# One rotation of five PSUM banks for both feed-forward products, and another order of emptying and scaling

**Trace summary.** How to read it: one execution, slowest core, us unless ns; L and a number is a source line. 1 busy time by engine, 2 the same in 40 slices (tenths; PEclk the granted TensorE clock), 3 DMA queues, 4 the chain that set the end, 5 groups by cost and what they waited for, 6 DMA issues and landing times.

```text
span 1732.3 us, 26788 instructions; the slowest of 8 cores (1723.0 to 1732.3 us)
## 1 busy us (share of the span) xinstructions
PE 1567.3 (90%) x9106; PEld 728.2 (42%) x9106; DVE 1071.3 (62%) x1545; ACT 860.9 (50%) x1256; POOL 107.9 (6%) x191
## 2 busy tenths in 40 slices
PE   2699899998999999999854889999999999999997
PEld 1344444444444444444421334444444444444443
DVE  3777740345565565656565666767667675766756
ACT  1466654755555555545440255554555555455442
POOL 3102000000000000000000001010100100000000
PEclk9899999999999999999987989999999999999999
DMA  9999146111223243322477392121211211132323
GB/s 149 171 191 200 60 159 127 47 48 39 70 71 89 71 110 90 74 68 68 91 122 163 85 154 56 37 61 34 54 42 31 59 49 46 37 110 78 122 94 134
DMA packets 100563, 154.18 MB, mean 89 GB/s; under 512 B 46816, under 2 KB 58512, under 8 KB 97232
## 3 DMA queue, kind: packets, MB, share of 16 engines
q0 software_dynamic: 34096, 63.85, 20.7%
q1 hardware_dynamic: 66336, 88.62, 18.1%
HBM read 123.91 MB, written 52.43 MB: 102 GB/s over the span
## 4 chain that ended last, share of the span: by engine, by line
PE 66%; DVE 11%; DMA 8%; issue 5%; DVEq 5%; ACT 3%; SPq 1%; POOL 0%; ACTq 0%; POOLq 0%
PE ps L551 18%; PE ps L375 11%; PE ps L576 7%; PE ps L477 6%; PE ps L467 5%; DMA AR<-x_in 4%; PE ps L581 4%; PE ps L294 3%; DMA AR<-scT 3%; PE ps L387 2%; PE ps L416 2%; DVEq L973 2%; DVE WA L850 2%; PE ps L425 2%; PE ps L453 2%
## 5 line engine op out<-in xcount | busy, mean ns | idle before, releaser
L697 ACT ACTIVATE AR<-ps 128x1024 bf16<-128x1024 f32 (+2 forms) x192 | 181.6, 974 | 118.0 <-PE ps L387 117.5
L551 PE MATMUL ps<-WA,WB 128*128 128x512 bf16 x1024 | 228.6, 384 | 7.1 <-DVE AR L948 3.8
L375 PE MATMUL ps<-XT,WA 128*128 128x512 bf16 x1024 | 231.1, 379 | 0.0
L779 ACT ACTIVATE AR<-AR,LNB,LNG 128x512 bf16<-128x512 bf16 x192 | 145.7, 806 | 163.7 <-DVE AR L1049 163.5
L1038 DVE TENSOR_TENSOR AR<-AR 128x512 bf16<-128x512 bf16 x192 | 81.4, 425 | 189.6 <-ACT AR L763 187.5
L763 ACT ACTIVATE AR<-ps,CB 128x512 bf16<-128x512 f32 x192 | 128.7, 683 | 139.8 <-PE ps L551 139.4
L551 PEld LDWEIGHTS ps<-WA,WB 128*128 128x128 bf16 x1024 | 100.7, 99 | 130.4 <-issue 14.2
L375 PEld LDWEIGHTS ps<-XT,WA 128*128 128x128 bf16 x1024 | 96.1, 98 | 122.6 <-issue 13.6
L467 PE MATMUL ps<-WA,AR 128*128 128x512 bf16 x512 | 127.0, 395 | 22.0 <-DVE AR L948 20.8
L905 DVE TENSOR_TENSOR AR<-AR,MLOC 128x3072 bf16<-128x3072 bf16 x48 | 84.3, 1757 | 79.0 <-ACT AR L697 79.0
L581 PE MATMUL ps<-XT,AR 128*128 128x512 bf16 x512 | 122.5, 383 | 11.7 <-DVE AR L1073 7.9
(11 more groups left out here) (140 smaller groups left out, 2039.3 us busy)
## 6 DMA issues: line engine op xcount, KB each, us to landing
AR<-scT POOLq DMA_DIRECT2D x48, 512.0 KB, 8.0
AR<-x_in POOLq DMA_DIRECT2D x64, 256.0 KB, 7.9
y<-AR SPq DMA_DIRECT2D x32, 512.0 KB, 3.2
xnT<-XT SPq DMA_DIRECT2D x8, 1024.0 KB, 10.4
remT<-AR SPq DMA_DIRECT2D x8, 1024.0 KB, 7.8
XT<-xnT SPq DMA_DIRECT2D x8, 1024.0 KB, 6.0
AR<-remT SPq DMA_DIRECT2D x64, 128.0 KB, 3.2
x<-AR SPq DMA_DIRECT2D x32, 256.0 KB, 3.2
```

The source lines that it names most:

```text
L375: mm = t.matmul(u.ap, w(c, p * 128, 128), xt(j % 2, c), start=(c == 0), stop=(c == 7))
L551: mm = t.matmul(u.ap, wmat(2 * k3, c, oc * 128, 128), rt(tt, c), start=(c == 0), stop=(c == 7))
L697: s.activation(dst[:, :, col + lo:col + hi], src[:, :, lo:hi], AF.Exp, scale=ISQ).then_inc(u.drained)
L779: s.activation(yb, yb, AF.Gelu, bias=LNB[:, 8 * i + c:8 * i + c + 1], scale=LNG[:, 8 * i + c:8 * i + c + 1]).then_inc(g_done)
```

**Old kernel.**

- time, median of 3 runs: 1741.26 us (1738.14 to 1861.91)
- profiled execution: span, slowest core: 1732.3 us (cores 1723.0 to 1732.3)
- TensorE busy: 1567.3 us (90%)
- VectorE busy: 1071.3 us (62%)
- ScalarE busy: 860.9 us (50%)
- mean granted TensorE clock, both dies: 0.979

**Computes.**

```python
def _dequant(q, scale):
    w = q.astype(jnp.float32) / 7.5 - 1.0
    return w * jnp.repeat(scale, GROUP, axis=1)

def _qlora_linear(x, q, scale, bias, la, lb):
    w = _dequant(q, scale)
    base = jnp.einsum('btd,od->bto', x, w) + bias
    lora = jnp.einsum('btr,or->bto', jnp.einsum('btd,rd->btr', x, la), lb)
    return base + lora
...
h = x                                   # 4096 tokens a core, D = 1024
for blk in range(3):
    i0, i1 = (2 * blk, 2 * blk + 1)
    y = _qlora_linear(h, qweights[i0], scales[i0], biases[i0], lora_a[i0], lora_b[i0])
    y = _layernorm(y, ln_gamma[blk], ln_beta[blk])
    y = jax.nn.gelu(y, approximate=False)
    y = _qlora_linear(y, qweights[i1], scales[i1], biases[i1], lora_a[i1], lora_b[i1])
    h = y + h
return h
```

**Patch.** Both products take their banks from one rotation of five, in the order J1, UX, UO, UD, J0. In the second half of `y2` VectorE empties a bank and then does the two scalings, instead of the other way round. The wait for the very first use of UX names one particular earlier use of the neighbouring tile S0.

```diff
+        fn = [0]
+
+        def nextf():
+            fn[0] += 1
+            return (J[0], J[1], UX, UO, UD)[fn[0] % 5]
...
-                u = junit["y1", s, oc] = (J[0], J[1], UX)[(8 * s + oc) % 3]
+                u = junit["y1", s, oc] = nextf()
                 k = u.take("y1", s, oc)
                 if k:
                     t.wait_ge(u.drained, k)
                 else:
-                    t.wait_ge(S0.drained, S0.n)
+                    t.wait_ge(S0.drained, S0.nth["sc", 8 * NJ - 1])
...
-                u = UO if oc % 2 == 0 else UD
+                u = junit["y2", s, oc] = nextf()
                 k = u.take("y2", s, oc)
                 t.wait_ge(u.drained, k)
...
             def y2_evac(sn, oc):
                 k3, tt = divmod(sn, NJ)
-                u = UO if oc % 2 == 0 else UD
+                u = junit["y2", sn, oc]
...
                 for oc in range(4, 8):
+                    y2_evac(sn, oc)
                     if sn + 1 < 3 * NJ:
                         scale_y(sn + 1, 2 * oc - 8)
                         scale_y(sn + 1, 2 * oc - 7)
-                    y2_evac(sn, oc)
                     if oc == 6 and sn < 2 * NJ:
                         dequant_w(17 + 2 * sn)
```

**After the run.** Faster: a run takes 1.5% less time than it did.

The changed kernel takes 1712.2 us (median), the kernel before 1739.7 us beside it: ratio 0.9845, 95% interval 0.9811 to 0.9879. The ratio leaves out executions in which one die showed a lower granted clock, as one of the changed kernel's four did (1976.78 us). The profiled execution took 1711.62 us, with a span of 1710.1 us. The forecast was 1722 us with a range of 1714 to 1738: the side was right, the size was not.

The account below looks back on a forecast made before the run. The prediction took TensorE to bound the feed-forward steps, with only its waits to win. Its terms, 17 + 3 - 1 = 19 us off 1741.26, gave a forecast of 1722 us, range 1714 to 1738.

Parts of the forecast that it names:

- TensorE sets the pace: Feed-forward steps: TensorE busy 221.81 of 227.00 us between 1260 and 1487 us, so only its waits can be won.
- the 18.7 us: Second products' waits for VectorE, 10.8 us at line 576 and 7.9 at line 581: nearly all back, say 17.
- The entry: Line 551, first GELUs: TensorE waits 3.4 us for ScalarE with three banks full; two more banks should cover 3.
- The last step: Line 581: the 3.8 us wait for the last GELU stays and grows behind one more emptying, 1 us lost.
- The early emptying: Second half of a step: a second product's bank is emptied before the two scalings (1.29 us), helping remove TensorE's waits.
- later scalings cost nothing elsewhere: Steps before the last: no loss from later scalings, because eight first products lie between a GELU and its use.
- the strongest way to the other side: Later scalings delay GELUs and ScalarE's emptying of first products: 1.29 us lost in each of 23 steps, giving 1752 us.
- The bound: All listed TensorE waits together are 25.9 us, so a gain of 2% (35 us) is out of reach.

**Why the prediction was right about the waits and wrong about their size.**

**The main cause.** One rotation of five PSUM banks, in place of three for the first products and two for the second, makes the gain: with it alone, VectorE's old order kept, the kernel took 0.9819 of the time before (0.9793 to 0.9845), against 0.9845 (0.9811 to 0.9879) for the whole change. In the steady steps TensorE had stopped once or twice a step for VectorE to empty a bank that the second product two before it had filled. With five banks it never stops there: in the first two sub-blocks, as core 1 shows them, it is busy 234.90 of 234.90 and 234.70 of 234.70 us. That step of the prediction (TensorE sets the pace, its waits for banks are all there is to win) was right.

**The step that failed: the size of those waits.** The prediction took the 18.7 us that the trace lists for TensorE's second products waiting for VectorE, and expected "nearly all", 17, back. All thirty waits went, and they were worth more than listed. The first two sub-blocks became 13.4 us shorter (241.80 to 234.90 and 241.20 to 234.70), with 10.8 us listed in them. The reason is in the rows: in one sub-block the same 1074 matmuls had a busy time of 236.01 us before and have 234.70 after. A matmul's record, whose end the profile models, is longer than the distance to the next start, so idle time counted from the end of the record begins too late. In a step of the kernel before (start, duration, engine, line; 551 is the first product, 576 the second):

```profile
1156.36 13.98 PE L551 MATMUL ps<-WA,WB 128*128 128x512 bf16 x64
...
1170.17 3.62 PE L576 MATMUL ps<-AR,XT 128*128 128x512 bf16 x16
...
1178.43 3.63 PE L576 MATMUL ps<-AR,XT 128*128 128x512 bf16 x16
```

Unhindered, 64 matmuls pass in 13.81 us (1156.36 to 1170.17), 216 ns each, while one record lasts 379 ns: 163 ns of a stop are hidden under it (eight stops in that sub-block, 1.3 us, which is by how much its busy time fell). The 16 matmuls that start at 1178.43 take 3.45 us at that distance and were through at 1181.88; the next one starts at 1182.52: 0.64 us lost where the trace lists 0.46 us of idle time. Thirty waits at 0.163 us each are 4.9 us, so that the 18.7 us listed were really about 23.6. The Trainium skill says the same of the engine, in TensorE: Matmul & The Clock Gate, "Step-by-step: what each phase is for": the drain of one matmul overlaps the fill of the next, so a stream is spaced by its columns and not by a matmul's latency; the trace agrees, with 216 ns between starts and 379 ns for a record.

**The entry was put too low.** The entry runs from a core's first matmul of a first product to its first of a second product. The prediction expected 3 us there, from the two more banks while ScalarE is still at the first GELUs. It was 4.8 (mean of eight cores), and with the five banks in the first two steps alone 4.7. The 3.4 us that it started from were those of one core; over the eight cores this wait was 3.4 to 6.2 us before (mean 5.0) and 1.1 to 2.8 after (mean 2.3). So it shrank by 2.8 in the mean and did not vanish. The prediction left out two other losses of the entry. Waits for VectorE to empty a bank of the attention's output product went from 0 to 3.9 us (mean 2.0) to 0 to 2.8 (mean 1.3). And the matmuls behind the stop for ScalarE passed slowly, at a granted clock of 0.50 right behind it on core 1: 40 of them took 10.07 to 11.63 us before, where 40 with undisturbed distances make a record of 8.79; in the changed kernel 24 are left and take 5.34 to 7.03. ScalarE has three banks to empty after the last GELU in the kernel before (763), and TensorE begins again behind the first:

```profile
1007.67 1.82 ACT L763 ACTIVATE AR<-ps,CB 128x512 bf16<-128x512 f32 x3
1008.49 10.13 PE L551 MATMUL ps<-WA,WB 128*128 128x512 bf16 x40 [3.39 <-ACT AR L763]
```

In the changed kernel there are five (769), with 24 instead of 40 matmuls left to do:

```profile
1009.18 2.96 ACT L769 ACTIVATE AR<-ps,CB 128x512 bf16<-128x512 f32 x5
1010.00 7.03 PE L557 MATMUL ps<-WA,WB 128*128 128x512 bf16 x24 [2.75 <-ACT AR L769]
```

**The last step costs more than was put.** The prediction subtracted 1 us for the last GELUs, which come behind one more emptying. The wait itself grew by 2.2 us, from 3.8 to 6.0, and what follows is slower too. Before, the restart and the last group of the program's matmuls:

```profile
1710.97 3.56 PE L581 MATMUL ps<-XT,AR 128*128 128x512 bf16 x8 [3.80 <-ACT AR L779]
...
1728.01 0.39 PE L584 MATMUL ps<-IDN,WA 128*128 128x128 bf16 x4
```

After:

```profile
1687.63 3.57 PE L587 MATMUL ps<-XT,AR 128*128 128x512 bf16 x8 [5.96 <-ACT AR L785]
...
1705.82 0.39 PE L590 MATMUL ps<-IDN,WA 128*128 128x128 bf16 x4
```

From restart to last group it is 17.04 us before and 18.19 after, so on these cores the last step gave back about 3.3 us. Over the eight cores the wait is 3.7 us in the mean before, 4.7 with the five banks and VectorE's old order, and 6.1 with the whole change; the stretch behind it is 16.6, 17.1 and 17.8. That is 3.7 us given back, over half of it by the new order. The stretch differs by up to 1.7 us between the cores of one kernel, so its part is the less certain.

**The sum.** In the steps (from the first second product to the last) about 23.6 us of waits were removed and about 3.3 given back, 20.3; measured 20.7. In place of 17 + 3 - 1 = 19 the terms are 23.6 + 4.8 - 3.3 = 25.1. The traces show 25.5 and the medians 27.5; the 2 us between the last two stay unexplained, and the interval of the ratio (21 to 33 us) covers both. Another 1.6 us of the distance to 1712.2 is the base: the forecast was taken off 1741.26, and beside the changed kernel the kernel before took 1739.7.

**The early emptying was credited with a share that it hasn't.** The prediction told of both halves as helping, and held that later scalings cost nothing elsewhere. The new order alone, with the old banks, took 0.998 of the time before (0.9965 to 0.9995): on core 1 the waits on VectorE fell to 7.9 us, but 10.8 us of new waits of the first products for ScalarE came up, behind the later GELUs. That is just the mechanism that the prediction named as the strongest way to the other side, at a smaller price than the 1.29 us a step put there. It does not appear in the changed kernel because five banks hold more first products while ScalarE is late. In one of its steps (core 4) ScalarE came to the first products 5.31 us after TensorE had begun them (1149.73 to 1155.04) and emptied four banks in a row, while TensorE went through all eight groups without a stop (1149.73 to 1163.55, 13.82 us).

**The bound.** The prediction held 2% to be out of reach because all listed waits make 25.9 us. The whole change did stay within 2%, but the argument was weak for the same reason as the sum: listed waits are a lower bound of what TensorE lost, and those of the entry ahead of 1000 us weren't in the list. The median gain, 27.5 us, is above that bound, and with the five banks alone the interval (0.9793 to 0.9845) reaches past 2%.

**What to carry to other kernels.**

Where one engine sets the pace and stops for a buffer, measure the stop from start to start: number of instructions times their undisturbed distance, not from the end of a record. Here one common rotation of the same five banks took away TensorE's waits for VectorE in the steps and shortened the one for ScalarE at the entry, while a change of order on the emptying engine only moved much of the wait from VectorE's buffers to ScalarE's. Before an order is changed, look at who waits for what now comes later, and at the last step, where nothing hides it.

**What the runs showed of the hardware.**

In the steps TensorE's granted clock fell only where TensorE had waited for microseconds, at the last GELU. After the wait of 3.80 us the kernel before ran at about half clock, 1.2 of 2.4 GHz, for nearly all of the next 3.6 us, a mean of 0.53 (the column after the five engines is the granted clock):

```profile
1710.90:1714.50 3.60, 3.53 (x11) 1.33 (x12) 0.91 (x1) 0.00 (x0) 0.00 (x0) 0.53 0.65 217
```

After the wait of 5.96 us the changed kernel had a mean of 0.56 over the next 6.6 us:

```profile
1687.60:1694.20 6.60, 6.57 (x22) 2.70 (x23) 0.69 (x1) 0.00 (x0) 0.00 (x0) 0.56 0.08 32
```

Such a wait did not bring the clock down each time: on cores 3 and 7 of the kernel before, after a wait of 3.62 us, it was 1.00 over the next 3.6 us, and the stretch from restart to last group took 15.4 to 15.5 us there, against 16.7 to 17.1 on the other six cores.

The short stops of the steps, one or two in some 30 us and at most 1.2 us long on the core shown, cost no clock at all: before it was 1.00 over 241.80 and 241.20 us and from 1500 to 1700 us in the third sub-block, and it is 1.00 after. The Trainium skill describes another outcome, for another kernel, in TensorE: Matmul & The Clock Gate, "A second HAM failure mode: psum-queue depth-cycling", where frequent short idle times from cycling through PSUM banks make the clock go down and up again. By that the gain would have been one of clock; the trace doesn't agree here, with 1.00 on both sides.
